# Edge groups of 46 columns, one block window fewer, and late edges merged into five columns

**Profile.** One profiled execution on the slowest core, in us unless ns is written; L12 is line 12 of the kernel. 1 busy time (PEld: TensorE's weight loads), 2 busy tenths in 40 slices (PEclk: granted clock), 3 DMA queues, 4 the chain that ended last, 5 costly groups with the idle time before them and its releaser, 6 DMA issues. The chain is left out here.

```text
span 4683.1 us, 71993 instructions
## 1 busy us (share of the span) xinstructions
PE 4465.6 (95%) x23707; PEld 3898.9 (83%) x23710; DVE 2899.6 (62%) x9382; ACT 937.2 (20%) x1918; POOL 2703.6 (58%) x2741
## 2 busy tenths in 40 slices
PE   7998778899999999999999889999999999999997
PEld 6888667788888888888888778888888888888886
DVE  5969954577777777787777445454545454444442
ACT  0000021112222222222222022222222222222222
POOL 4857513366666666667663565656565656565630
PEclk9979989999999999999999899999999999999998
DMA  4000023133333333333332533333333333333320
GB/s 95 1 1 1 1 81 96 55 112 112 115 110 112 112 115 109 111 111 113 110 111 66 153 106 98 103 96 105 95 105 95 105 94 105 95 105 95 105 69 6
DMA packets 207891, 419.97 MB, mean 90 GB/s; under 512 B 63809, under 2 KB 124385, under 8 KB 207713
## 3 DMA queue, kind: packets, MB, share of 16 engines
q0 software_dynamic: 115200, 314.73, 23.3%
q1 hardware_dynamic: 85169, 77.10, 5.4%
q10 hardware_dynamic: 7344, 26.12, 1.7%
HBM read 372.46 MB, written 45.31 MB: 89 GB/s over the span
## 5 line engine op out<-in xcount | busy, mean ns | idle before, releaser
L1799 POOL DMA_INDIRECT gather_region<-table,idx_stage x2400 | 2306.6, 961 | 1348.0 <-issue 619.8
L1876 PE MATMUL ps<-gather_region,acc 128*125 128x257 f32 (+1 forms) x4800 | 1148.3, 381 | 6.6 <-DMA gather_region<-table 4.8
L1876 PEld LDWEIGHTS ps<-gather_region,acc 128*125 128x125 f32 x4800 | 886.9, 188 | 140.1 <-DMA gather_region<-table 5.2
L2663 PE MATMUL ps<-work,acc 128*128 128x250 f32 x4000 | 907.6, 376 | 4.7 <-ACT work L2511 4.7
L2663 PEld LDWEIGHTS ps<-work,acc 128*128 128x128 f32 x4000 | 748.9, 191 | 85.6 <-ACT work L2511 3.9
L1830 DVE TENSOR_SCALAR acc<-iota_free,gather_region 128x125 f32<-128x125 f32 x2420 | 674.6, 356 | 93.8 <-PE ps L1876 79.3
L2424 DVE SCALAR_TENSOR_TENSOR x_res<-ps,work,x_res 125x256 f32<-125x256 f32 x700 | 306.0, 479 | 669.6 <-PE ps L273 668.3
L2511 ACT ACTIVATE work<-ps,col_bias 128x250 f32<-128x250 f32 x1000 | 415.0, 467 | 1302.3 <-PE ps L2663 1301.7
L273 PE MATMUL ps<-acc,work 128*125 128x256 f32 x2800 | 660.7, 379 | 0.0
L273 PEld LDWEIGHTS ps<-acc,work 128*125 128x125 f32 x2800 | 525.6, 188 | 75.1
L409 POOL TENSOR_TENSOR acc<-acc 128x900 f32<-128x900 bf16 (+1 forms) x228 | 373.4, 1659 | 225.7 <-PE ps L659 184.9
(11 more groups left out here) (311 smaller groups left out, 3800.1 us busy)
## 6 DMA issues: line engine op xcount, KB each, us to landing
gather_region<-table,idx_stage POOLq DMA_INDIRECT x2400, 2.8
window_blocks<-gather_region SPq DMA_DIRECT2D x102, 250.0 KB, 2.3
gather_region<-window_blocks ACTq DMA_DIRECT2D x51, 500.0 KB, 4.0
table<-work SPq DMA_DIRECT2D x50, 250.0 KB
x_res<-in_x SPq DMA_DIRECT2D x5, 1250.0 KB
acc<-table SPq DMA_DIRECT2D x25, 250.0 KB
out<-x_res SPq DMA_DIRECT2D x25, 250.0 KB
acc<-in_L_ffn_expert_w SPq DMA_DIRECT2D x3, 1536.0 KB
```

The lines of the kernel that those rows point to most:

```text
L1799: nc.gpsimd.indirect_dma_start(out=m.long_rows[:, n % LONG, 0:D], out_offset=None, in_=m.table[layer], in_offset=bass.IndirectOffsetOnAxis ...
L1876: nc.tensor.matmul(m.ps[0:T, 6 + k, 0:width], m.long_hot[:, slot % rings * PRODUCTS + j, :], m.long_rows[:, n % LONG, 0:width], start=n % ...
L2663: last = nc.tensor.matmul(ps[:, bank, o * GN:(o + 1) * GN], w[:, at + e, h, o * P:(o + 1) * P], of[:, h, :], start=h == 0, stop=h == 1)
```

**Starting point.**

- median of 3 runs: 4681.03 us (4677.08 to 4693.08)
- profiled execution: 4684.86 us, span 4683.1 us
- TensorE busy: 4465.6 us (95%)
- VectorE busy: 2899.6 us (62%)
- GpSimd busy: 2703.6 us (58%)
- ScalarE busy: 937.2 us (20%)
- mean granted TensorE clock: 0.975
- chain that ended last: PE 39%, DVE 4%, issue 1%; by line L2663 10%, L1876 10%, L273 6%, L1885 3%

**Computes.**

```python
dst = minimum((6250 * uniform(200000) ** 2).astype(int32), 49999)   # then src, dst sorted by dst
src = randint(200000, 0, 6250)
...
edge_index = stack([src, dst])
xn = layernorm(x)
x = x + L0_gnn(xn, edge_index, edge_weight, W) + L0_mix(xn)    # out[src] += edge_weight * (xn @ W.T)[dst]
x = x + L0_ffn(layernorm(x))                                   # 8 experts, top 2
xn = layernorm(x)
x = x + L1_gnn(xn, edge_index, edge_weight, ...) + L1_mix(xn)  # weights normalised by the degree of both ends
x = x + L1_ffn(layernorm(x))                                   # 6 experts, top 2
```

**Change tried.** Groups get 46 columns, so that 34 suffice, in two halves of 17. The first 11 groups instead of 12 are summed as windows, 7 windows instead of 8; the chunks of a tile stay at 24. The late edges of each partition and group are numbered by a scan, and those with number 1 to 5 are gathered into five merged columns (bin, weight, key, rank) by masked multiplications and reductions (`merge`, 13 steps per half). The merge of the first half is put between main steps of the second half, that of the second half behind the main steps. The late pass then has 2 x 5 steps. Rank counts of a half lie in two adjoining PSUM banks as one run of 850, the matmuls on them split at 512.

```diff
-GR, CW, OVER = 35, 45, 1
-HG, LATE = 18, 33
+GR, CW, OVER = 34, 46, 1
+HG, LATE, MERGED = 17, 33, 5
...
-WINDOWS = ((0, 4), (4, 6), (6, 7), (7, 8), (8, 9), (9, 10), (10, 11), (11, 12))
+WINDOWS = ((0, 4), (4, 6), (6, 7), (7, 8), (8, 9), (9, 10), (10, 11))
...
-    steps += [(half, c) for c in range(LATE, CW) for half in range(2)]
+    steps += [(half, c) for half in range(2) for c in range(MERGED)]
+    MERGE_STEPS = 3 + 2 * MERGED
...
+            def merge(half, n):
+
+                j, ranks_in = (n - 3) // 2, late_ranks[:, half, :]
+                dve.wait_ge(ranked, (half + 1) * CW)
+                chain.settle()
+                if n == 0:
+                    chain.did(nc.vector.tensor_scalar(is_late, ranks_in, P + RAISE, None, ALU.is_ge))
+                elif n == 1:
+                    chain.did(nc.vector.tensor_tensor_scan(number, restart, is_late, 0.0, ALU.mult, ALU.add))
+                elif n == 2:
+                    chain.did(nc.vector.tensor_tensor(is_late, number, is_late, ALU.mult))
+                elif n % 2 == 1:
+                    for f in (BIN, WEIGHT, KEY):
+                        chain.did(nc.vector.scalar_tensor_tensor(
+                            picked[:, f * HG * LC:(f + 1) * HG * LC].rearrange("p (g c) -> p g c", c=LC),
+                            is_late.rearrange("p (g c) -> p g c", c=LC), j + 1.0,
+                            fields[:, f, half * HG:(half + 1) * HG, LATE:CW], ALU.is_equal, ALU.mult))
+                    chain.did(nc.vector.scalar_tensor_tensor(picked[:, 3 * HG * LC:4 * HG * LC], is_late, j + 1.0, ranks_in, ALU.is_equal, ALU.mult))
+                else:
+                    chain.did(nc.vector.tensor_reduce(merged[:, half, :, j, :], picked.rearrange("p (f g c) -> p f g c", f=4, c=LC), AX.X, ALU.add))
...
+                if 0 <= i - CW - 2 < MERGE_STEPS:
+                    merge(0, i - CW - 2)
...
-            dve.wait_ge(placed, MAIN)
-            dve.wait_ge(over_kept, 4)
-            chain.link(nc.vector.memset(reset, 1.0))
-            chain.link(nc.vector.memset(reset.rearrange("p (b g) -> p b g", g=2 * HG)[:, :, 0], 0.0))
+            assert MAIN % 2 == 0
+            dve.wait_ge(placed, MAIN - 1)
+            dve.wait_ge(over_kept, 2)
...
-            chain.link(nc.vector.tensor_scalar(spare, late, P + RAISE, 4096.0, ALU.is_lt, ALU.mult))
-            chain.link(nc.vector.scalar_tensor_tensor(late, late, -RAISE, spare, ALU.add, ALU.add))
+            for n in range(MERGE_STEPS):
+                merge(1, n)
+            chain.settle()
...
-            for n in (2 * s - 2, 2 * s - 1):
+            for n in range(2 * s - 2, min(2 * s, NW)):
                 block = m.blocks0[:, n * T:(n + 1) * T] if layer == 0 else m.blocks1[:, k, n * T:(n + 1) * T]
                 last = nc.tensor.matmul(m.ps[0:T, 6 + k, 0:width], block, m.window_rows[:, n, 0:width], start=False, stop=False)
...
-        for i in range(BUILT):
-            c = 2 * s + i
+        for i, c in enumerate(builds(slot)):
```

More of the change, by code:

```diff
@@ L49 @@
 AHEAD = 3 * BATCH
-HALF_WINDOWS = NW // 2
+HALF_WINDOWS = 4
 assert GR * CW * P >= E and (GR - 1) * CW * P < E and PER % LONG == 0 and SLOTS % RINGS[0] == 0 and SLOTS % RINGS[1] == 0
-assert WG == SLOTS and all(hi <= 8 or lo >= 8 for lo, hi in WINDOWS) and WINDOWS[HALF_WINDOWS][0] == 8
+assert SLOTS - 2 < WG <= SLOTS and all(hi <= 8 or lo >= 8 for lo, hi in WINDOWS) and WINDOWS[HALF_WINDOWS][0] == 8
 FULL = 33 * NT
@@ L277, in sort_edges_and_table @@
 def sort_edges_and_table(nc, m, sem, a):
[L281 to L285, removed]
+    raw = [m.flat[:, n * GR * CW:(n + 1) * GR * CW] for n in range(4)]
+    scratch_at = 4 * GR * CW
+    src_i, dst_i, dst_f = raw[0].bitcast(I32), raw[3].bitcast(I32), raw[3]
+    bins, ew, key = raw[0:3]
+    fields = m.flat[:, 0:3 * GR * CW].rearrange("p (f g c) -> p f g c", f=3, c=CW)
+    BIN, WEIGHT, KEY, RANK = range(4)
     by_group = lambda flat: flat.rearrange("p (g c) -> p g c", c=CW)
@@ L291, in sort_edges_and_table @@
     assert pay_at + 2 * HG * 2 * NT <= NT * D
-    hots = raw[1][:, 0:3 * HG * NT // 2].bitcast(BF16).rearrange("p (s n) -> p s n", s=3)
+    hots = raw[3][:, 0:3 * HG * NT // 2].bitcast(BF16).rearrange("p (s n) -> p s n", s=3)
     slots = m.region[:, 0:2 * HG * P].rearrange("p (s g n) -> p s g n", s=2, n=P)
     ps, small = m.ps, m.small
+    counts = [ps[:, 2 * n:2 * n + 2, :].rearrange("p a b -> p (a b)")[:, 0:HG * NT] for n in range(2)]
     products_at = pay_at + 2 * HG * 2 * NT
@@ L302, in sort_edges_and_table @@
     before_dst = m.region[:, 2 * HG * P:m.free_at]
[L303 to L307, removed]
+    LC = CW - LATE
+    late_count, merged_count = 2 * HG * LC, 2 * 4 * MERGED * HG
+    late_ranks = before_dst[:, 0:late_count].rearrange("p (h n) -> p h n", h=2)
+    merged = before_dst[:, late_count:late_count + merged_count].rearrange("p (h f c g) -> p h f c g", h=2, f=4, g=HG)
+    at = late_count + merged_count
+    ranks = before_dst[:, at:at + 4 * HG].rearrange("p (s g) -> p s g", s=4)
+    at += 4 * HG
+    unused = m.w[:, 5:12, :, :].rearrange("p a k d -> p (a k d)")
+    at_w = [sum((NT * 2 * HG, 4 * HG * LC, HG * LC, HG * LC, HG * LC)[:n]) for n in range(6)]
+    reset, picked, is_late, number, restart = (unused[:, at_w[n]:at_w[n + 1]] for n in range(5))
     tile_stats = before_dst[:, at:at + 6 * NT].rearrange("p (t f) -> p t f", f=6)
@@ L310, in sort_edges_and_table @@
     MAIN = len(steps)
-    steps += [(half, c) for c in range(LATE, CW) for half in range(2)]
+    steps += [(half, c) for half in range(2) for c in range(MERGED)]
+    MERGE_STEPS = 3 + 2 * MERGED
     groups = [min(HG, GR - half * HG) for half in range(2)]
-    BATCH_AT = (0, 5, 10, WG, 17, 22, 27, 32, GR)
+    BATCH_AT = (0, 5, 10, WG, *range(WG + 5, GR, 5), GR)
     BATCHES = len(BATCH_AT) - 1
@@ L349, in rank_of, with field @@
         half, c = steps[i]
-        return late_ranks[:, half, c - LATE, :] if i < MAIN and c >= LATE else ranks[:, i % 4, :]
+        if i < MAIN and c >= LATE:
+            return late_ranks[:, half, :].rearrange("p (g c) -> p g c", c=LC)[:, :, c - LATE]
+        return ranks[:, i % 4, :]
+    def field(i, f):
+        half, c = steps[i]
+        return merged[:, half, f, c, :] if i >= MAIN else fields[:, f, half * HG:(half + 1) * HG, c]
     def placed_in(i, n):
@@ L402, in _ @@
             for i, (half, c) in enumerate(steps):
-                n, first = groups[half], half * HG
+                n = groups[half]
                 pool.wait_ge(hot_ready, i + 1)
@@ L407, in _ @@
                 hot = hots[:, i % 3, 0:n * NT].rearrange("p (g b) -> p g b", b=NT)
-                for f, of in enumerate((key, ew)):
-                    nc.gpsimd.tensor_tensor(pay[:, i % 2, 0:n, f * NT:(f + 1) * NT], hot,
-                                            by_group(of)[:, first:first + n, c].unsqueeze(2).to_broadcast([P, n, NT]),
+                for at, f in ((0, KEY), (NT, WEIGHT)):
+                    nc.gpsimd.tensor_tensor(pay[:, i % 2, 0:n, at:at + NT], hot, field(i, f).unsqueeze(2).to_broadcast([P, n, NT]),
                                             ALU.mult).then_inc(paid, 1)
@@ L418, in _ @@
             nc.vector.memset(by_group(ew)[:, GR - 1, :], 0.0).then_inc(pads_set, 1)
-            nc.vector.memset(bins[:, GR * CW:2 * HG * CW], NT + 1.0).then_inc(prepared, 1) if 2 * HG > GR else None
+            chain.did(nc.vector.memset(reset, 1.0))
+            chain.did(nc.vector.memset(restart, 1.0))
+            chain.settle()
+            chain.did(nc.vector.memset(reset.rearrange("p (b g) -> p b g", g=2 * HG)[:, :, 0], 0.0))
+            chain.did(nc.vector.memset(restart.rearrange("p (g c) -> p g c", c=LC)[:, :, 0], 0.0))
             chain.did(nc.vector.memset(zeros, 0.0))
@@ L428, in _ @@
             dve.wait_ge(edges_in, 16 * 9)
-            of = bins[:, 0:GR * CW]
-            chain.did(nc.vector.tensor_copy(raw[1], dst_i))
+            of = bins
+            chain.did(nc.vector.tensor_copy(dst_f, dst_i))
             chain.link(nc.vector.tensor_copy(key, src_i))
@@ L435, in _ @@
             chain.link(nc.vector.scalar_tensor_tensor(key, of, -float(T), key, ALU.mult, ALU.add))
-            chain.link(nc.vector.scalar_tensor_tensor(key, raw[1], float(P), key, ALU.mult, ALU.add))
+            chain.link(nc.vector.scalar_tensor_tensor(key, dst_f, float(P), key, ALU.mult, ALU.add))
             nc.vector.tensor_scalar(key, key, 1.0, None, ALU.add).then_inc(prepared, 1)
-            chain.link(nc.vector.tensor_scalar(bases, by_group(raw[1])[0:1, 0:WG, 0], float(N - P), None, ALU.min))
+            chain.link(nc.vector.tensor_scalar(bases, by_group(dst_f)[0:1, 0:WG, 0], float(N - P), None, ALU.min))
             for lo, hi in WINDOWS:
@@ L449, in build @@
             def build(i):
-                half, c = steps[i]
                 if i > 2:
@@ L458, in build @@
                 nc.vector.tensor_tensor(hots[:, i % 3, :].rearrange("p (g b) -> p g b", b=NT),
```

(92 more changed lines are left out.)

**Effect.** The edit saved 2.5% of the run time.

The kernel takes 4567.05 us, the median of 4 runs (4561.8 to 4573.23), against 4683.18 us (4677.08 to 4693.08) for the kernel before on the same chip: a ratio of 0.9749, 95% interval 0.973 to 0.9768, about 116 us less. The span of the profiled execution is 4564.9 us, 118.2 less than before.

The account below looks back on a forecast made before the run. VectorE was taken to bound the sort's late pass and TensorE the layers; 4681 - 81 (late pass) + 6 (open merge) - 54 (layers) = 4552 us, main steps and first merge at 0; predicted 4553 us, range 4530 to 4580.

Parts of the forecast that it names:

- Late pass 81 us less: Late pass of the sort: VectorE sets the pace, 24 steps become 10, 135 us become 54, 81 us less.
- Open merge (of the second half, behind the main steps), net +6 us: Second half's merge behind the main steps: estimated 12.5 us, some 6 us given back by displaced and covered work, so +6.
- Main steps and first merge 0, within 8 us: Main steps, 92 instead of 90, with the first half's merge between them: together no change, within 8 us.
- Layers 54 us less: Both layers, on TensorE: 100 window products fewer (0.51 us each) and 50 block parts (0.30 or less), estimated 54 us less.
- VectorE's builds lie off the path: Layers: the two vector builds saved per block part lie off the path; no saving was counted for them.
- The way to slower, a lower granted clock or DMA waits for much of the span: Merge or layers: lower TensorE clock or DMA waits; 3% more span at half speed gives about 4700 us; slower 0.02.

**Why the prediction was nearly right.**

The main cause of the measured outcome is the late pass of the sort. It went from 24 steps of 5.6 us to 10 of 5.4, that is from 135.2 to 55.2 us, because VectorE ran through it without idling before and after. With the merge of late edges alone undone, the kernel took 4628 us instead of 4567. The second cause is TensorE's shorter stream in the two layers: with its matmuls alone put back, the kernel took 4612 us, 45 more.

- **Late pass 81 us less:** measured 80.0. A step's length read from the timeline, times the steps left out, held, since nothing else set the pace of that pass. With 26 steps at the same widths it took 139.7 us.
- **Open merge (of the second half, behind the main steps), net +6 us:** measured +6.5. It takes 14.3 us rather than the 12.5 that were estimated from one reduction's time (a round took 2.57 us instead of 2.2); what it displaces was undersized too, so the sum came out partly by luck.
- **Main steps and first merge 0, within 8 us:** measured +2.6, the balance of two sizes that the forecast did not name, and so in part luck. The first half got 4.9 us shorter (the second begins at 239.8 instead of 244.7 us), and the part of the merge that fell on full-clock steps cost 8.3 us: taking it two steps at a time, so that it was over before the clock came back, brought the four steps concerned from 23.3 to 15.0 us. A part of it is clock: in the changed kernel TensorE waited 3.29 us for the delayed step, and its granted clock then fell once more (0.53 from 323 to 334 us).
- **Layers 54 us less:** this is the term that was mis-sized. From the statistics behind the sort to the end 47.3 us went, 3.4 of them ahead of layer 0's first block copy, where nothing had been left out yet. The price of the work was right: in layer 0's steady part, where TensorE is busy 200 of 200 us, the period of a pair of tiles fell by 1.32 us, which is two window products (each adds one window's rows to a tile's sum) at 0.435 us and two block parts at 0.22 us as they stand back to back in the timeline. What failed is the step that counted this saving for every tile and put any change elsewhere in the layers at nothing:
  - The start of layer 0, up to the first steady period, became 4.7 us longer (396.1 to 400.7), though products were left out there too. Two gaps between block copies grew, the first by 4.4 and the fifth by 2.7 us; the others up to there fell by 0.7 us or less. In the first, the first gather was issued 2.2 us later, TensorE waited 2.39 us for it, and its granted clock was lower (0.87, before 0.94); in the fifth the granted clock was lower as well (0.80, before 0.87). It is not what the products are worth: in the kernel with the merge alone undone, which leaves out the same products, that start took 393.0 us, and layer 0 from first to last block copy 31.4 us less than before, near the full price of about 33 (25 pairs at 1.31); and putting the matmuls back into the changed kernel made its layer 0 32.5 us longer. How the lost time splits between the late gather and the clock, no run shows.
  - In layer 1 a period lost two products, 0.87 us, and fell by only 0.69 us on average (77.02 to 76.33). TensorE now reaches the matmul of the experts' biases before VectorE has added the expert whose PSUM bank it needs, and waits 6.0 us in 21 periods, 0.29 each, against 0.10 of idle time in all before. With TensorE's work put back the wait is 0.4 us.
- **VectorE's builds lie off the path:** right. With 100 of them put back (34 us of VectorE time) the kernel took 4567.9 us.
- **The way to slower, a lower granted clock or DMA waits for much of the span:** it came only in small, at the first merge and at the start of layer 0, as told above. The layers' steady parts stood at a granted clock of 1.00 in both kernels. The mean went from 0.975 to 0.966, but a part of that is in the records: those of the kernel before show 1.00 from 30 to 100 us, where its main steps took 7.4 us as at half clock (some 4 us later on), and those of the changed kernel 0.54.

The predicted 4553 us (the terms add up to 4552) lay 14 us below the median of 4567. In the profiled executions 7 us are the layers' term and 4 the sort's (71 instead of 75); the rest is no more than single executions of one kernel differ, 11 to 16 us.

**What to carry to other kernels.**

Where one engine runs a loop without idle time and the others wait, a loop trip can be priced from the timeline, and here that held to about a per cent, whether trips were taken away or put back (80.0 us for 81, 139.7 for 26 steps of 5.39). Where an engine's stream is shortened only a little in every period, look at the engine that is next in line: the saving is paid in full only until its result becomes the wait, as in layer 1. Price the start of a stage apart from its steady periods: here a later gather and a lower clock took back 7 us of some 33. Work to be slipped between steps of a busy engine belongs into the stretch in which another engine holds those steps up, and it has to be over when that stretch ends.

**What the hardware showed that was not expected.**

**VectorE is held by GpSimd.** Three merge operations of 221 elements take 0.99 us together when GpSimd is idle and 3.49 us while GpSimd's multiplications of 850 elements run, and an addition of 17 elements took 0.17 us in most late steps and 1.62 and 1.48 us in two that met a GpSimd operation. All of these read two operands from SBUF; the spread of 2176 elements, whose first operand lies in PSUM, stayed at 2.42 us, with GpSimd busy for up to 1.99 us of it. The Trainium skill, "GPSIMD Engine Reference", section Specifications, says that GpSimd's SBUF interfaces are shared with VectorE and contend with instructions that have two SBUF inputs. The trace agrees: the 3.49 us are about as long as GpSimd's two operations beside them, 3.33 us.

**A half clock under a busy engine.** TensorE's granted clock fell to 0.5 (1.2 GHz) at the change of halves, after it had waited 3.08 and 1.59 us, and eight or nine main steps took some 7.0 us (3.7 at full clock) although TensorE was busy 49.1 of 50 us there. The kernel before has it too, and it ended within a step of the same place in all six traces. What brings the clock back no run shows.

**A late first gather.** In the changed kernel and the three that share its short late pass layer 0 needed 55 to 57 us from its first block copy to that of the next tile, in the two with a long late pass 50 to 53 us. GpSimd's first gather came 3.2 us after its indices in the changed kernel, 1.0 in those two. TensorE's granted clock in the 20 us from the first block copy on was 0.81 to 0.91 in the first four and 1.00 in those two. Why the gather came late was not found out.
